# Row maxima from one half of the keys plus the relu of the product with the keys' difference; VectorE subtracts the maxima from 12 tiles of a pair of steps instead of 6

**Profiler page.** How to read it: one execution, slowest core, us unless ns; L and a number is a source line. 1 busy time by engine, 2 the same in 40 slices (tenths; PEclk the granted TensorE clock), 3 DMA queues, 4 the chain that set the end, 5 groups by cost and what they waited for, 6 DMA issues and landing times.

```text
span 1349.1 us, 26951 instructions
## 1 busy us (share of the span) xinstructions
PE 1325.4 (98%) x10010; PEld 773.5 (57%) x10010; DVE 1152.1 (85%) x1534; ACT 762.3 (57%) x1073; POOL 1198.8 (89%) x567
## 2 busy tenths in 40 slices
PE   7999999999999999999999999999999999999898
PEld 4555555555555555555555555555555555555488
DVE  7889989888998989898888999898888989888505
ACT  5555665555556656555556575555555655555482
POOL 3789999998999999998999999998999999999936
PEclk9999999999999999999999999999999999999999
DMA  2111212221111122121122212221121111111574
GB/s 84 32 35 59 65 45 80 66 58 42 58 66 50 58 66 74 42 65 58 47 62 66 58 42 62 62 65 43 58 65 35 51 50 48 45 51 50 162 268 124
DMA packets 110655, 88.22 MB, mean 65 GB/s; under 512 B 70463, under 2 KB 84543, under 8 KB 110525
## 3 DMA queue, kind: packets, MB, share of 16 engines
q1 hardware_dynamic: 110524, 86.48, 21.1%
HBM read 70.19 MB, written 16.25 MB: 64 GB/s over the span
## 4 chain that ended last, share of the span: by engine, by line
PE 88%; DVE 4%; POOL 4%; issue 3%; ACT 1%; DMA 0%; POOLq 0%; SPq 0%; DVEq 0%; ACTq 0%
PE acc L591 31%; PE scores L533 23%; PE peaks L519 13%; PE extra L439 8%; PE scores L540 5%; PE extra L451 4%; POOL prob_sum L945 3%; PE scores L664 2%; DVE half_maxes L1082 2%; PE extra L480 1%; PE extra L487 0%; PE extra L462 0%; POOL att L901 0%; DVE half_maxes L1105 0%; ACT probs L793 0%
## 5 line engine op out<-in xcount | busy, mean ns | idle before, releaser
L945 POOL TENSOR_TENSOR prob_sum<-prob_sum,probs 128x1024 f32<-128x1024 f32 x384 | 916.6, 2387 | 77.1 <-ACT probs L793 32.0
L1082 DVE TENSOR_REDUCE half_maxes<-peaks 128x2 f32<-128x1024 f32 x500 | 612.2, 1224 | 111.7 <-PE peaks L519 104.7
L793 ACT ACTIVATE probs<-scores 128x1024 f32<-128x1024 f32 x322 | 323.3, 1024 | 473.1 <-PE scores L540 472.9
L591 PE MATMUL acc<-probs,vals 128*64 128x512 f32 x2048 | 493.2, 602 | 0.0
L519 PE MATMUL peaks<-k_hi,q_hi 64*128 64x512 f32 x1008 | 277.7, 451 | 4.9 <-DVE half_maxes L1082 3.4
L533 PE MATMUL scores<-q_hi,k_hi 64*128 64x512 f32 x1024 | 251.5, 393 | 4.7 <-DVE probs L1115 4.7
L533 PE MATMUL scores<-q_hi,k_lo 64*128 64x512 f32 x1024 | 250.2, 391 | 0.0
L533 PE MATMUL scores<-q_lo,k_hi 64*128 64x512 f32 x1024 | 249.2, 389 | 0.0
L591 PEld LDWEIGHTS acc<-probs,vals 128*64 128x64 f32 x2048 | 128.0, 136 | 211.3 <-issue 204.1
L1115 DVE TENSOR_TENSOR probs<-scores,max_rep 128x1024 f32<-128x1024 f32 x190 | 230.8, 1215 | 4.8 <-PE scores L533 3.2
L519 PEld LDWEIGHTS peaks<-k_hi,q_hi 64*128 64x128 f32 x1008 | 116.5, 183 | 193.6 <-DVE half_maxes L1082 116.1
(11 more groups left out here) (176 smaller groups left out, 1245.0 us busy)
## 6 DMA issues: line engine op xcount, KB each, us to landing
max_rep<-max_scratch SPq DMA_DIRECT2D x63, 512.0 KB, 3.8
inv_sum<-inv_scratch SPq DMA_DIRECT2D x128, 128.0 KB, 2.9
att_scratch<-att SPq DMA_DIRECT2D x48, 256.0 KB, 2.0
probs<-att_scratch SPq DMA_DIRECT2D x8, 512.0 KB, 5.0
max_scratch<-turned SPq DMA_DIRECT2D x252, 1.0 KB
split_back<-att_scratch SPq DMA_DIRECT2D x6, 512.0 KB, 5.0
sums<-sum_scratch SPq DMA_DIRECT2D x128, 8.0 KB, 2.1
max_rows<-max_scratch SPq DMA_DIRECT2D x126, 2.0 KB
```

What stands on the lines that cost most here:

```text
L591: last = mm(acc[own[h], :], vals[(s // 2) % 2][:, j, own[h]], probs[j][:, h, :], start=(k == 0), stop=(k == KT - 1), tile_position=col[h])
L793: sa.activation(probs[j][:, :, :], src[:, :, :], ACT.Exp, scale=DH ** -0.5).then_inc(probs_ready, 1)
L945: gp.tensor_tensor(prob_sum[s % 2][:, :, :], before[:, :, :], probs[order(s)[j]][:, :, :], ALU.add).then_inc(probs_summed, 1)
L1082: v.tensor_reduce(half_maxes[:, :, f // 2, f % 2], peaks[:, :, :], AX.X, ALU.max).then_inc(peaks_read, 1)
```

**Old kernel.**

| what | value |
|---|---|
| time, median of 3 runs | 1354.43 us (1353.93 to 1369.75) |
| span of the profiled execution | 1349.1 us |
| TensorE matmuls busy | 1325.4 us (98%) |
| TensorE weight loads busy | 773.5 us (57%) |
| VectorE busy | 1152.1 us (85%) |
| ScalarE busy | 762.3 us (57%) |
| GpSimd busy | 1198.8 us (89%) |
| chain that ended last | PE 88%; DVE 4%; POOL 4%; issue 3%; ACT 1% |

**Computes.**

```python
xn = layernorm(x)
Q, K, V = (xn @ Wq), (xn @ Wk), (xn @ Wv)          # 16 heads of 64
raw  = einsum('bshe,bthe->bsth', Q, K / 8)
attn = softmax(raw, axis=2)                        # over the 1024 keys t
A = gelu(einsum('bsth,bthe->bshe', attn, V))
s = xn + A @ Wpost
g = silu(mx_quantised(xn) @ mx_quantised(w).T + bias)
out = x + s * g                                    # all in float32
```

**Modification.** The maximum over all keys of a query row is max(a, b), where a and b are its products with the first and with the second key half. It is now formed as a + relu(b - a). From the third step's third query tile on, TensorE first multiplies the queries with the difference of the key halves (`differenced`), ScalarE writes the relu of it to SBUF (`rectify`), TensorE writes the product with the first key half into the same PSUM banks (`lower`), and VectorE adds both and takes the maximum in one instruction for each head (`reduce_pair`). The two reductions of a query tile go. VectorE forms the key difference once for each pair of heads (`subtract_keys`). `BY_VECTOR` goes from four and two tiles in even and odd steps to eight and four. The order of projections changes (both key halves first), and one of the attention buffers and the storage of gate lines that are not written yet serve as room for the relu and the key differences.

The diff, cut to its core:

```diff
-    BY_VECTOR = ((0, 2, 4, 6), (0, 6))
+    BY_VECTOR = ((0, 1, 2, 3, 4, 5, 6, 7), (0, 2, 4, 6))
...
+    def in_order(n):
...
+        if n % HP == 0:
+            return ("k", 0), ("q", 0), ("k", 1), ("q", 1)
+        return ("k", 0), ("k", 1), ("q", 0), ("q", 1)
...
+    def paired(s, r):
+        at = (s + 1, r + 2) if r < 2 else (s + 2, r - 2)
+        return at if s > 0 and at[0] < NS else None
+
+    def pair_number(s, t):
+        return 4 * (s - 2) + t - 1
...
+            def differenced(s, t):
+                z, first_q = (s // 2) % 2, ((s % 2) * QT + t) * P
...
+                    pe.wait_ge(pair_reduced, pair_number(s, t) - 1)
+                for h in (0, 1):
+                    last = mm(peaks[:, h, :], q_hi[z][own[h], first_q:first_q + P], k_diff(s // 2)[own[h], :],
+                              start=True, stop=True, tile_position=row[h])
+                last.then_inc(diffs_filled, 1)
+
+            def lower(s, t, h):
+                return peaked(s, 2 * t, h)
+
+            def lower_peaks(s, t):
+                pe.wait_ge(rises_ready, pair_number(s, t))
+                lower(s, t, 0)
+                lower(s, t, 1).then_inc(lower_filled, 1)
...
+            def score_and_project(s, j, use, at):
...
+                for i in range(3):
+                    first_half = projected(use, 0, i)
+                    scored(s, j, 1, i)
+                first_half.then_inc(half_projected, 1)
+                if at is not None:
+                    pe.wait_ge(rises_ready, pair_number(*at))
+                if by_vector(s, j):
+                    if at is not None:
+                        lower(*at, 0)
+                        lower(*at, 1).then_inc(lower_filled, 1)
+                    pe.wait_ge(half_projected, PROJECTED.index(use) + 1)
                     for i in range(3):
...
+                        last = scored(s, j, 0, i)
+                        second_half = projected(use, 1, i)
...
+                        if at is not None:
+                            differenced(*at)
+                        score(s, 2 * r)
+                        if among(s, r) is not None:
+                            score_and_project(s, 2 * r + 1, among(s, r), at)
+                        else:
+                            score(s, 2 * r + 1)
+                            if at is not None:
+                                lower_peaks(*at)
...
+            def rectify(s, t):
+                act.wait_ge(diffs_filled, pair_number(s, t))
+                sa.activation(rises, peaks[:, :, :], ACT.Relu).then_inc(rises_ready, 1)
...
+                    if paired(s, r) is not None:
+                        rectify(*paired(s, r))
                     exps(s, 2 * r)
...
+            def subtract_keys(n):
+                k = k_hi[n % 2]
...
+                v.tensor_tensor(k_diff(n)[:, :], k[:, HALF:S], k[:, 0:HALF], ALU.subtract).then_inc(k_diff_ready, 1)
+
+            def reduce_pair(s, t):
+                dve.wait_ge(lower_filled, pair_number(s, t))
...
+                for h in (0, 1):
+                    last = v.tensor_tensor_reduce(rises[:, h, :], peaks[:, h, :], rises[:, h, :], 1.0, -3.0e38, ALU.add, ALU.max,
+                                                  half_maxes[:, h, t, 0:1])
+                last.then_inc(pair_reduced, 1)
...
-                    for at in todo[:1]:
-                        if s > 0:
-                            reduce_peaks(*at)
                     if by_vector(s, 2 * r):
                         subtract_maxima(s, 2 * r)
...
-                    for at in todo[1:2]:
-                        reduce_peaks(*at)
                     if s == 0:
...
+                    elif at is not None:
+                        reduce_pair(*at)
+                    if by_vector(s, 2 * r + 1):
+                        subtract_maxima(s, 2 * r + 1)
```

More of the change, by code:

```diff
@@ L62, in extras, with projection, last_for_even_step @@
         return before, behind
+    def in_order(n):
+        if n == 0:
+            return ("q", 0), ("k", 0), ("q", 1), ("k", 1)
+        if n == 1:
+            return ("q", 0), ("k", 0), ("k", 1), ("q", 1)
+        if n % HP == 0:
+            return ("k", 0), ("q", 0), ("k", 1), ("q", 1)
+        return ("k", 0), ("k", 1), ("q", 0), ("q", 1)
+    def projection(n, i):
+        name, half = in_order(n)[i]
+        return name, n, half
+    def last_for_even_step(n):
+        return projection(n, 2)
     def among(s, r):
@@ L67, in among, with fills @@
         if s == 0:
-            return (("q", 1, 0), ("k", 1, 0), ("k", 1, 1), ("q", 1, 1))[r]
+            return projection(1, r)
         if s % 2 == 0 and n + 1 < NP and r < 3:
-            return (("k", n + 1, 0), ("k", n + 1, 1), ("q", n + 1, 1))[r]
+            return projection(n + 1, r + 1)
         if s % 2 == 1 and n + 2 < NP and r == 3:
[L72 to L80, removed]
+            return projection(n + 2, 0)
+    def fills(r):
+        return [(1 + k // 8, k % 8) for k in range(3 * r, 3 * r + 3)]
+    def paired(s, r):
[3 more added lines that the diff above has]
+        return 4 * (s - 2) + t - 1
     FILLS = [("v", 0, 0), ("v", 0, 1)]
@@ L91, in gated_attention_kernel, with row_loads_until, swapped @@
     fill_number = {use: i for i, use in enumerate(u for u in FILLS if u[0] != "quant")}
-    BY_VECTOR = ((0, 2, 4, 6), (0, 6))
+    BY_VECTOR = ((0, 1, 2, 3, 4, 5, 6, 7), (0, 2, 4, 6))
     def by_vector(s, j):
         return s > 0 and j in BY_VECTOR[s % 2 if s < NS - 1 else 0]
+    def row_loads_until(s):
+        return 32 * sum(not all(by_vector(e, j) for j in range(KT)) for e in range(1, s + 1))
+    def swapped(s, r):
+        return by_vector(s, 2 * r) and not by_vector(s, 2 * r + 1)
     def order(s):
-        return [j ^ 1 if by_vector(s, j - j % 2) else j for j in range(KT)]
+        return [j ^ 1 if swapped(s, j // 2) else j for j in range(KT)]
     def exps_until(s, j):
@@ L150, in gated_attention_kernel, with att_of, stores_before @@
         w_q, w_k = att[HP - 2], att[HP - 1]
+        rises = att[HP - 1][:, :].rearrange("p (h k) -> p h k", h=2)
+        EARLY = NP - HP
+        SHARED = HP - 1
+        def att_of(p):
+            return p % SHARED if p < EARLY else p - EARLY
+        def stores_before(p):
+            if p < EARLY:
+                return p // SHARED
+            return sum(1 for e in range(EARLY) if att_of(e) == att_of(p))
         half_maxes = sb("half_maxes", [P, 2, QT, 2])
@@ L243, in high_number @@
             name, n, half = use
-            return 4 * n + 1 + ([("q", 0), ("k", 0), ("q", 1), ("k", 1)] if n == 0 else [("q", 0), ("k", 0), ("k", 1), ("q", 1)]).index((name, half))
+            return 4 * n + 1 + in_order(n).index((name, half))
         def above(eng, s, value):
@@ L304, in load_maxima @@
                 above(sp, scores_ready, KT * (s - 1))
-                for h in (0, 1):
+                for h in (0, 1) if row_loads_until(s) > row_loads_until(s - 1) else ():
                     sp.dma_start(max_rows[s % 2][h * DH:h * DH + 1, :].bitcast(F32),
@@ L351, in _ @@
                     load_sums(s - 1)
-                for p in {NS - 8: (0,), NS - 3: (1, 2, 3), NS - 2: (4, 5, 6, 7)}.get(s, ()):
-                    sp.wait_ge(stored[p], 32 * (B - 1))
+                for p in {NS - 3: (1, 2, 3), NS - 2: (4, 5, 6, 7, 0)}.get(s, ()):
+                    sp.wait_ge(stored[att_of(p)], 32 * stores_before(EARLY + att_of(p)))
                     sp.wait_ge(xn_ready, 2 * B)
-                    if p > 0:
-                        is_filled(sp, ("v", NP - 1, 1))
+                    is_filled(sp, ("v", NP - 1, 1))
+                    if p == 0:
+                        sp.wait_ge(diffs_filled, pair_number(NS - 1, QT - 1))
                     load_att(p)
@@ L511, in peak_ready @@
                     pe.wait_ge(highs_ready, 4 * (s // 2) + 2 + f + 2 * (s % 2))
-                copied = sum(1 for r in range(4) if fills(0, r)[0] < (s, f))
+                copied = sum(1 for r in range(4) if fills(r)[0] < (s, f))
                 above(pe, peaks_read, 8 * s + f - copied)
@@ L525, in peak @@
                 peaked(s, f, 1).then_inc(peaks_filled, 1)
+            def differenced(s, t):
+                z, first_q = (s // 2) % 2, ((s % 2) * QT + t) * P
+                if t == 0:
+                    pe.wait_ge(highs_ready, high_number(("q", s // 2, s % 2)))
+                    if s % 2 == 0:
+                        pe.wait_ge(k_diff_ready, s // 2)
+                if pair_number(s, t) == 1:
+                    pe.wait_ge(k_diff_ready, 1)
+                    pe.wait_ge(peaks_read, 16)
+                    pe.wait_ge(peaks_copied, 4)
+                else:
[10 more added lines that the diff above has]
+                lower(s, t, 1).then_inc(lower_filled, 1)
             def scored(s, j, h, i):
@@ L553, in score, with projection_ready @@
                     pe.wait_ge(probs_ready, exps_until(last_s, last_j))
[L554 to L557, removed]
-                else:
```

(79 more changed lines are left out.)

51 lines of the change are left out of this document (31 added, 20 removed).

**Estimate beforehand.** TensorE was taken as the limit through the middle, busy 1146.82 of 1150 us. From 1354 us, 44 us of matmuls went off and 16 us of new waits came on: 1326 us, range 1300 to 1368.

**After the run.** The kernel now needs 11.8% more time.

The changed kernel took 1515.78 us (median of 4 runs, 1513.23 to 1523.25). Against the kernel before that is a ratio of 1.1181, 95% interval 1.1113 to 1.1249. The prediction was 1326 us, with a range of 1300 to 1368. Times are medians of fast runs unless a single run is named, and one further run of the kernel before, at 2154.02 us, is left out.

A forecast was written before the change was run, and what follows sets the result against it.

The forecast's parts named there:

- 190 couples of matmuls: On TensorE, 190 tiles over the run each lose two side-by-side matmuls adding row maxima, 0.23 us a couple, 44 us saved.
- The relu was priced: On ScalarE, 8 relus of about 1.03 us a pair of steps, some 260 us in all, leaving it under 80% busy.
- The pair reduction was priced: On VectorE, 8 fused passes over 1024 elements a pair of steps, estimated from the subtraction at 1.25 to 1.4 us.
- GpSimd's own work: GpSimd's floor, 32 x 36.5 us beside start and tail, was said to come close to the limit as well.
- the term for new waits: In quarter steps, a chain through three engines with TensorE behind the relu: 0.1 to 0.2 us each, 12 to 25 us.
- The way named for the other side: Relu queues behind an exponential awaiting a late subtraction; TensorE stalls 0.5 us or more each quarter step; about 1375 us.
- VectorE's sum: VectorE's work falls by about 1 us of 36 in a pair of steps, so it hardly moves.
- bunched in the even steps: VectorE's work gathers in even steps, where all eight tiles are now its own; no separate time was given.

**Why the prediction was wrong.**

**What was right.** The change was expected to take 190 couples of matmuls from TensorE, which at 0.23 us each are 44 us: the matmuls for the maxima fell from 628 to 248, which is 190 couples. The 44 us are an estimate from the distance of two starts, and no run shows them alone. The relu was priced at some 260 us of ScalarE and took 251.4 us. The pair reduction was priced at 1.25 to 1.4 us for 1024 elements and is two instructions of 0.686 us with starts 0.61 us apart, a little less than that. GpSimd's own work did not become the limit: it stayed at 1202.2 us, against 1198.8 us before, and only its idle time grew.

**The step that failed** is the term for new waits: the chain of difference, relu, second half and reduction was given 0.1 to 0.2 us in each of about 125 quarter steps, 12 to 25 us in all. TensorE's idle time rose by 152.9 us, from 23.7 to 176.6 us. Of these 176.6 us 143 are three waits: 62.4 us for the pair reduction (31 waits), 45.9 us for the relu (68) and 35.1 us for the key difference (30). That is 1.1 us for each of 129. The count of 125 comes near to 129 by luck, as it was meant to be that of the quarter steps with such a chain, and of these there are 246, one for each relu. At the prediction's own price they would be 25 to 49 us. The matmuls were busy for 12.8 us more instead of 44 us less. About 41 us of that difference are the clock: after some of the gaps TensorE ran at the lower of its two levels (1.2 GHz; 0.50 granted from 604.95 to 608.10 us, after a gap of 2.13 us), and the mean granted clock was 0.973 against 0.999 before. The other 16 us have not been taken apart. The Trainium skill, "TensorE: Matmul & The Clock Gate" (Part 1: The HAM clock gate), says that TensorE's clock is gated by how busy it has been recently, and that idle it is at 1.2 GHz; the trace agrees, with 0.43 us for a couple of matmuls behind the gap against 0.23 us elsewhere.

The way named for the other side, TensorE standing 0.5 us or more in each quarter step behind a late relu, for about 1375 us, pointed the right way with one of three causes and was 140 us too low.

**The main cause of the measured outcome** is that VectorE's results reach TensorE too late, while TensorE, VectorE and ScalarE each work through one fixed order: the six more subtractions and the slower copy on VectorE are 112 of the 161 us, and the detour through ScalarE 41 us. Taking the parts off one after the other, from 1515.78 us back to 1354 us:

| what was changed | us | step |
|---|---|---|
| the changed kernel | 1515.78 | |
| the eight maxima joined by a reduction instead of a copy | 1459.43 | -56.4 |
| and VectorE subtracts from 6 tiles instead of 12 | 1403.56 | -55.9 |
| and TensorE does not wait for the relu (the relu still runs, and the maxima leave the second key half out) | 1362.36 | -41.2 |
| the kernel before, beside the last of these | 1354.29 | -8.1 |

The steps depend on the order in which they are taken: with 6 tiles the copy costs 12.7 us (in one run) instead of 56.4, and with 12 tiles the cut wait gives 22.6 us instead of 41.2.

*The largest part before its saving is the six subtractions.* They cost 56 us although they were to save 44, so about 100 us; without any wait for the relu it is 74.5 + 44 = 119 us. The prediction counted VectorE's sum, which does hardly move (1141.4 us with the copy replaced, 1152.1 before). It noted that the work is bunched in the even steps, but gave that no price; and with 6, 8 and 12 tiles (1403.56, 1434.07 and 1459.43 us) the two subtractions added in the odd steps cost 30.5 us and the four in the even steps 25.4 us. TensorE does not wait for a sum. Before, it needed only reductions, and the first of a quarter stood at the head, ahead of the subtraction. Now the product with the key difference needs the pair reduction, which stands behind a subtraction, and once in a pair of steps the key difference, which stands behind two. With the reduction in place of the copy TensorE waited 33.8 us for the first and 30.1 us for the second; with 6 tiles there is no wait for the pair reduction left, and 9.0 us for the key difference. Moving the key difference and part of the quantisation in VectorE's order took most of both waits away and gave 8 us only, since others appeared (30.3 us before the projections); moving one exponential behind the relu gave nothing (1459.11 us). So the number of subtractions is shown as the cause, and neither of the two orders that were tried is. It is not shown which order, if any, would carry 12 subtractions.

*The second part is one copy.* The prediction did not look at the joining of the maxima, which turned from a reduction of 170 ns into a copy of 1163 ns. Put back as a reduction it took 148 to 165 ns, each time beside a running addition of GpSimd's, and the kernel took 1459.43 us. Each of the 62 copies ended 24 to 35 ns after the end of the addition that was running when it began. The Trainium skill, "SBUF — State Buffer" (Who interferes with whom), says that copies and casts of VectorE can, depending on their operands, take a port pair that is shared with GpSimd, that the one of the two engines that comes second is blocked until the other's instruction is over, that a `tensor_reduce` on Trainium2 never contends, and that an instruction with two SBUF inputs contends with a GpSimd instruction that reads SBUF. By that rule the trace agrees three times: the copy of 128 x 8 numbers, the reduction of 148 to 165 ns in its place, and the key difference. Its two inputs lie in SBUF, and in the kernel with 12 tiles and no wait for the relu it met an addition 27 of 31 times, took 1.99 us in the median instead of 0.68 us, and ended 0.55 us after the addition.

*The third part is the way through ScalarE.* Before, a query tile's maxima went from TensorE to VectorE. Now they go from TensorE to ScalarE, back to TensorE and on to VectorE, with one pair of PSUM banks, in every quarter. With 6 tiles and the same number of matmuls and passes on every engine, taking TensorE's wait for the relu away brought 1403.56 down to 1362.36 us. The 8 us that stay have not been taken apart; the new order of the projections is among what they may hold.

**What to carry to other kernels.**

Where an engine that is 98% busy takes its inputs in order from others, price a change by what stands ahead of each of its inputs in the other engine's queue, not by that engine's busy sum: here, with the copy replaced, the sum of VectorE was the same within 1% (1141.4 against 1152.1 us) and the kernel 8% slower. A helper instruction of a few numbers is worth a look at the profile after a change, since its price can be that of a wait for another engine (a copy of eight numbers a row was 56 us with 12 subtracted tiles and 13 us with 6). Where an engine comes in as a middle step between two instructions of the limiting engine, ask what the limiting engine does in between: here the wait for the middle step was worth 41 us with 6 tiles. A second buffer for that step may help; none was tried.

**What the runs showed of the hardware.**

A copy from SBUF to SBUF on VectorE, 128 x 8 f32 to fp32r, took 171 to 173 ns where GpSimd ran nothing and up to 1764 ns beside GpSimd's additions of 2.4 us: in the changed kernel all 62 such copies ended 24 to 35 ns after an addition's end. A `tensor_reduce` over one element that moves the same numbers took 148 to 165 ns, with an addition running each time.

A VectorE `tensor_tensor` with both inputs in SBUF (128 x 512) took 0.68 us undisturbed and 1.99 us in the median in the kernel where it mostly met GpSimd, and ended 0.55 us after GpSimd's instruction. At the place that was looked at, the addition behind it took 2.66 us instead of 2.38 and ended 2.26 us after the key difference: the one that comes second waits.

The fused add and maximum of 128 x 512 from PSUM and SBUF took 686 ns, with an accumulator read of 83 ns that overlaps the next instruction.
